# Projection's matrices laid on a diagonal, the experts' second matrix as the standing operand, and the experts' weights fetched in the projection stage

## The diff under test

It has four parts.

- In `project`, the projection's and the gate's matrices are laid twice on the diagonal of a zeroed tile of 128 rows. One matmul then serves two tiles of tokens, and the results come out in the order of the tiles, in four banks; the residual is added bank by bank.
- In `experts`, the second matrix is the standing operand and the hidden values move (224 or 112 columns). The results have channels on partitions; ScalarE adds the bias while it copies them out, and TensorE transposes them back to slots on partitions (`back`), one unit later.
- Tiles are copied by VectorE into a tile without gaps (`pack`), so that one transpose turns two of them. In VectorE's program `pack` of chunk c+1 stands after the end of chunk c-1. The PSUM tiles for turned tiles and for the second layer are one each instead of two.
- The weights of the experts live in tiles that are made before `project` and are fetched in it, behind the loads of the first two images.

```diff
-        wproj, wgate = sb("p_wproj", [2 * C, C]), sb("p_wgate", [2 * C, E])
+        wproj, wgate = sb("p_wproj", [2 * C, 2 * C]), sb("p_wgate", [2 * C, 2 * E])
...
-        HERE = NT // 4
-        COUNTS_AT = 128
+        BANK = 8
+        BANKS = [(j, min(j + BANK, NT)) for j in range(0, NT, BANK)]
+        COUNTS_AT = 256
...
+            sp.wait_ge(emptied, 2)
             for h in range(2):
-                sp.dma_start(wproj[h * C:(h + 1) * C, :], d.wproj).then_inc(loaded, 16)
-                sp.dma_start(wgate[h * C:(h + 1) * C, :], d.wgate).then_inc(loaded, 16)
+                sp.dma_start(wproj[h * C:(h + 1) * C, h * C:(h + 1) * C], d.wproj).then_inc(loaded, 16)
+                sp.dma_start(wgate[h * C:(h + 1) * C, h * E:(h + 1) * E], d.wgate).then_inc(loaded, 16)
             sp.dma_start(bproj[:, :], d.bproj.unsqueeze(0).partition_broadcast(TP)).then_inc(loaded, 16)
             sp.dma_start(bgate[:, :], d.bgate.unsqueeze(0).partition_broadcast(TP)).then_inc(loaded, 16)
             load(0)
             load(1)
+            for h in range(2):
+                sp.dma_start(k.w1[h * C:(h + 1) * C, :, :], d.w1.rearrange("e c f -> c e f")).then_inc(k.weights, 16)
+                sp.dma_start(k.b2[h * C:(h + 1) * C, :], d.b2.rearrange("e c -> c e"), allow_slow_non_contiguous=True).then_inc(k.weights, 16)
+            sp.dma_start(k.b1[:, :, :], d.b1.rearrange("e (c p) -> p e c", p=128), allow_slow_non_contiguous=True).then_inc(k.weights, 16)
+            sp.dma_start(k.w2[:, :, :, :], d.w2.rearrange("e (c p) n -> p e c n", p=128)).then_inc(k.weights, 16)
...
-                for r in range(NT // 2):
-                    for h in range(2):
-                        mm = pe.matmul(psP[:, 2 * h + r // HERE, r % HERE * C:(r % HERE + 1) * C],
-                                       yT[h * C:(h + 1) * C, r * TP:(r + 1) * TP], wproj[h * C:(h + 1) * C, :],
-                                       start=True, stop=True)
-                mm.then_inc(projected, 1)
+                for g, (j0, j1) in enumerate(BANKS):
+                    for j in range(j0, j1, 2):
+                        mm = pe.matmul(psP[:, g, (j - j0) * C:(j - j0 + 2) * C], yT[:, j // 2 * TP:(j // 2 + 1) * TP],
+                                       wproj[:, :], start=True, stop=True)
+                    mm.then_inc(projected, 1)
 
             def routed(b):
                 pe.wait_ge(normed, b + 1)
...
                 if b:
                     pe.wait_ge(tallied, b)
                 for r in range(NT // 2):
-                    for h in range(2):
-                        mm = pe.matmul(psL[h][:, r * E:(r + 1) * E], tT[h * C:(h + 1) * C, r * TP:(r + 1) * TP],
-                                       wgate[h * C:(h + 1) * C, :], start=True, stop=True)
+                    mm = pe.matmul(psL[0][:, 2 * r * E:2 * (r + 1) * E], tT[:, r * TP:(r + 1) * TP], wgate[:, :],
+                                   start=True, stop=True)
                 mm.then_inc(logits, 1)
...
-                dve.wait_ge(projected, b + 1)
-                for h in range(2):
-                    for g in range(2):
-                        mine = slice(2 * HERE * g + h, 2 * HERE * (g + 1) + h - 1, 2)
-                        dve.tensor_tensor(w[:, mine, C:2 * C], psP[:, 2 * h + g, 0:HERE * C].rearrange("p (j c) -> p j c", c=C),
-                                          xt[:, mine, :], ALU.add).then_inc(x2_made, 1)
+                for g, (j0, j1) in enumerate(BANKS):
+                    dve.wait_ge(projected, len(BANKS) * b + g + 1)
+                    dve.tensor_tensor(w[:, j0:j1, C:2 * C], psP[:, g, 0:(j1 - j0) * C].rearrange("p (j c) -> p j c", c=C),
+                                      xt[:, j0:j1, :], ALU.add).then_inc(x2_made, 1)
...
-                for h in range(2):
-                    link.after(dve.tensor_tensor(lg[:, h:NT:2, :], psL[h][:, 0:NT // 2 * E].rearrange("p (j e) -> p j e", e=E),
-                                                 bgate[:, :].unsqueeze(1).to_broadcast([TP, NT // 2, E]), ALU.add), 9)
-                link.all()
+                link.then(dve.tensor_tensor(lg[:, :, :], psL[0][:, 0:NT * E].rearrange("p (j e) -> p j e", e=E),
+                                            bgate[:, :].unsqueeze(1).to_broadcast([TP, NT, E]), ALU.add))
...
+            dve.memset(wproj[:, :], 0.0).then_inc(emptied, 1)
+            dve.memset(wgate[:, :], 0.0).then_inc(emptied, 1)
...
-        w1 = sb("e_w1", [2 * C, E, F])
-        w2 = sb("e_w2", [128, E, F // 128, C])
-        b1 = sb("e_b1", [128, E, F // 128])
-        b2 = sb("e_b2", [TP, E, C])
+        w1, w2, b1, b2 = k.w1, k.w2, k.b1, k.b2
         xg = [sb(f"e_xg{i}", [TP, XG, XW]) for i in range(3)]
         xT = [sb(f"e_xT{u}", [2 * C, HALF_WIDE]) for u in range(2)]
         hT = [sb(f"e_hT{u}", [128, 2, 2, HALF_WIDE]) for u in range(2)]
+        yT = [sb(f"e_yT{u}", [2 * C, HALF_WIDE]) for u in range(2)]
         v, lim, lim2 = (sb(x, [TP, XG, C]) for x in ("e_v", "e_lim", "e_lim2"))
         fin = sb("e_fin", [TP, XG, C], I32)
         ids = [sb(f"e_ids{u}", [TP, XG], U32) for u in range(2)]
         yo = [sb(f"e_yo{u}", [TP, XG, C]) for u in range(2)]
-        psX = [ps(f"e_psX{u}", [2 * C, 512]) for u in range(2)]
+        xs = [sb(f"e_xs{u}", [TP, XG, C]) for u in range(2)]
+        psX, psY = (ps(x, [2 * C, 512]) for x in ("e_psX", "e_psY"))
         psH = [ps(f"e_psH{u}", [128, 2, 512]) for u in range(2)]
-        psY = [ps(f"e_psY{i}", [TP, 512]) for i in range(2)]
-        loaded, turned, x_out, hid, relud, outed, y_taken, finished = (sem("e_" + x) for x in (
-            "loaded", "turned", "x_out", "hid", "relud", "outed", "y_taken", "finished"))
+        psV = [ps(f"e_psV{u}", [TP, 512]) for u in range(2)]
+        sent = [sem(f"e_sent{u}") for u in range(2)]
+        packed, turned, x_out, hid, relud, outed, y_out, backed, v_made, finished = (sem("e_" + x) for x in (
+            "packed", "turned", "x_out", "hid", "relud", "outed", "y_out", "backed", "v_made", "finished"))
         x_in = [sem(f"e_x_in{i}") for i in range(3)]
-        sent = [sem(f"e_sent{u}") for u in range(2)]
...
-            for h in range(2):
-                sp.dma_start(w1[h * C:(h + 1) * C, :, :], d.w1.rearrange("e c f -> c e f")).then_inc(loaded, 16)
-            sp.dma_start(b1[:, :, :], d.b1.rearrange("e (c p) -> p e c", p=128), allow_slow_non_contiguous=True).then_inc(loaded, 16)
-            sp.dma_start(w2[:, :, :, :], d.w2.rearrange("e (c p) n -> p e c n", p=128)).then_inc(loaded, 16)
-            sp.dma_start(b2[:, :, :].rearrange("p e n -> p (e n)"),
-                         d.b2.rearrange("(a e) n -> a (e n)", a=1).partition_broadcast(TP)).then_inc(loaded, 16)
...
-                    pe.wait_ge(x_in[c % 3], 16 * (c // 3 + 1))
-                if m >= 2:
-                    pe.wait_ge(x_out, m - 1)
+                    pe.wait_ge(packed, c + 1)
+                if m >= 1:
+                    pe.wait_ge(x_out, m)
                 for r in range(pairs):
-                    for h in range(2):
-                        mm = pe.matmul(psX[m % 2][h * C:(h + 1) * C, r * TP:(r + 1) * TP], xg[c % 3][:, first + 2 * r + h, 0:C],
-                                       k.ident[0:TP, 0:TP], start=True, stop=True)
+                    mm = pe.transpose(psX[:, r * TP:(r + 1) * TP],
+                                      xs[c % 2][:, first + 2 * r:first + 2 * r + 2, :].rearrange("p j c -> p (j c)"),
+                                      k.ident[0:TP, 0:TP])
                 mm.then_inc(turned, 1)
...
             def outputs(m):
                 c, first, pairs = place(m)
-                e = c // XC
+                e, n = c // XC, pairs * TP
                 pe.wait_ge(relud, 2 * (m + 1))
-                for g in range(2 * pairs):
-                    half, at = divmod(XG * c + first + g, XU)
-                    r, h = divmod(g, 2)
-                    if at == 0 and half >= 2:
-                        pe.wait_ge(y_taken, half - 1)
-                    for i in range(2):
-                        mm = pe.matmul(psY[half % 2][:, at * C:(at + 1) * C], hT[m % 2][:, i, h, r * TP:(r + 1) * TP],
-                                       w2[:, e, i, :], start=i == 0, stop=i == 1)
+                if m >= 1:
+                    pe.wait_ge(y_out, m)
+                for i in range(2):
+                    for h in range(2):
+                        mm = pe.matmul(psY[h * C:(h + 1) * C, 0:n], w2[:, e, i, :], hT[m % 2][:, i, h, 0:n],
+                                       start=i == 0, stop=i == 1)
                 mm.then_inc(outed, 1)
 
-            pe.wait_ge(loaded, 16 * 5)
-            for m in range(-2, UNITS):
+            def back(m):
+                c, first, pairs = place(m)
+                pe.wait_ge(y_out, m + 1)
+                if m >= 2:
+                    pe.wait_ge(v_made, m - 1)
+                for r in range(pairs):
```

(83 more changed lines are left out.)

## The computation

```python
out = (full + x_prune) @ W_proj + b_proj
x = x + out                                   # 16 x 3136 tokens of 64 channels
t = _ln_t(x)                                  # normalised over the channels
logits = t @ gate_w + gate_b                  # 64 -> 8
probs = softmax(logits); idx = argmax(probs)
pos = (cumsum(one_hot) * one_hot).sum(-1) - 1 # the token's place in its expert's buffer
buf[idx, pos] = t                             # pos < capacity
hmid = relu(einsum('ecd,edf->ecf', buf, w1) + b1[:, None, :])   # 64 -> 256
ybuf = einsum('ecf,efd->ecd', hmid, w2) + b2[:, None, :]        # 256 -> 64
y = nan_to_num(ybuf[idx, pos] * (prb * kept))
x = x + y
```

## Baseline

| what | value |
|---|---|
| median of three runs | 10730.66 us |
| the profiled execution, its own time | 10726.99 us |
| its span | 10725.3 us |
| busy: PE, DVE, ACT, POOL | 75%, 80%, 71%, 22% |
| stretch 0 to 2150 us (before attention's main part), granted clock | 0.85 |
| stretch 2150 to 9000 us, granted clock | 0.61 |
| GpSimd's scatters in `project` (448) | 474.9 us busy, 175.8 us idle before, 132.4 of it issue |
| GpSimd's scatters in `experts` (560) | 564.2 us busy, 308.3 us idle before, 160.2 of it issue, 148.0 waiting for DVE |
| first fetch of the experts' weights issued at | 9855.66 us |
| first matmul of `experts` at | 9872.13 us |
| the first two first layers of 224 columns | from 9873.83 for 1.86 us, from 9876.19 for 1.75 us |
| a chunk in steady state (e_lim at 10199.66 and at 10214.88) | 15.22 us |
| TensorE busy, 10200 to 10500 us | 300.00 of 300.00 us |

### One profiled run, no edit

The page is one execution under the profiler, slowest core; times in us unless marked ns, Lnnn a source line. Parts: engine busy times, 40 slices in busy tenths (PEclk is TensorE's granted clock), DMA queues, the critical chain, the costliest instruction groups (busy, mean ns, idle before and its releaser), DMA issues. The chain is left out here.

```text
span 10725.3 us, 166394 instructions
## 1 busy us (share of the span) xinstructions
PE 8027.7 (75%) x45265; PEld 5243.5 (49%) x45265; DVE 8630.9 (80%) x26258; ACT 7589.9 (71%) x12361; POOL 2345.1 (22%) x1944
## 2 busy tenths in 40 slices
PE   6777688857768788787788787885766787543998
PEld 6666455534434444444444444443433444443887
DVE  7888566659999999999999999998988999553333
ACT  5767222239879999999999999997977899221222
POOL 4666221210000000000000000000000000576766
PEclk9999866656556666666666666665656666555555
DMA  3332011100000000000000000000000000442111
GB/s 107 90 90 84 22 24 27 27 25 14 17 13 18 15 20 18 15 19 19 15 18 19 16 18 18 16 19 13 16 15 13 16 16 15 93 106 69 50 54 38
DMA packets 669924, 352.17 MB, mean 33 GB/s; under 512 B 587281, under 2 KB 605680, under 8 KB 665056
## 3 DMA queue, kind: packets, MB, share of 16 engines
q1 hardware_dynamic: 607920, 242.84, 10.3%
q0 software_dynamic: 58624, 60.72, 2.1%
q10 hardware_dynamic: 2384, 37.11, 0.9%
HBM read 200.20 MB, written 147.72 MB: 32 GB/s over the span
## 5 line engine op out<-in xcount | busy, mean ns | idle before, releaser
L1185 PE MATMUL a_psT<-a_qt,a_kt 74*122 74x366 bf16 x3456 | 1563.7, 452 | 777.3 <-ACT a_pT L1266 622.8
L1350 DVE MAX8 a_near<-a_below 122x8 f32<-122x219 f32 (+1 forms) x5760 | 1768.8, 373 | 0.1
L1188 PEld LDWEIGHTS a_psT<-a_weigh,a_drops 122*122 122x122 bf16 x10368 | 1579.6, 191 | 210.0 <-issue 16.3
L1266 ACT ACTIVATE a_pT<-a_psT 122x732 f32<-122x732 f32 (+1 forms) x1920 | 1372.0, 715 | 361.9 <-PE a_psT L1188 345.2
L1343 DVE SCALAR_TENSOR_TENSOR a_below<-a_s,a_te,a_signs 122x1097 f32<-122x1097 f32 x1152 | 1547.1, 1353 | 79.0 <-remote 74.8
L1274 ACT ACTIVATE a_junk<-a_s,a_aim 122x1097 bf16<-122x1097 f32 x1152 | 1377.0, 1203 | 289.3 <-DVE a_s L1417 289.3
L1188 PE MATMUL a_psT<-a_weigh,a_drops 122*122 122x122 bf16 x10368 | 1532.8, 274 | 11.4 <-issue 11.4
L1201 PE MATMUL a_psO<-a_pT,a_v 122*32 122x366 f32 x6912 | 1409.3, 701 | 0.0
L1274 ACT ACTIVATE a_signs<-a_s,a_te 122x1097 bf16<-122x1097 f32 x1152 | 1401.9, 1220 | 4.9 <-DVE a_te L1335 4.9
L1274 ACT ACTIVATE a_junk<-a_s,a_te 122x1097 bf16<-122x1097 f32 x1152 | 1387.6, 1207 | 0.0
L1515 POOL DMA_DIRECT2D a_dst<-o x15 | 13.8, 918 | 6118.9 <-DMA o<-a_o 6118.9
(11 more groups left out here) (375 smaller groups left out, 14383.3 us busy)
## 6 DMA issues: line engine op xcount, KB each, us to landing
xbuf<-r_blank ACTq DMA_DIRECT2D x16, 1990.6 KB
e_xg<-xbuf SPq DMA_DIRECT2D x56, 568.8 KB, 4.1
r_bc<-pr SPq DMA_DIRECT2D x16, 1372.0 KB, 7.1
a_k<-kT SPq DMA_DIRECT2D x384, 51.5 KB
a_q<-qT SPq DMA_DIRECT2D x384, 51.5 KB
a_kt<-kT SPq DMA_DIRECT2D x384, 51.5 KB
a_qt<-qT SPq DMA_DIRECT2D x384, 51.5 KB
r_xt<-in_x SPq DMA_DIRECT2D x16, 784.0 KB
```

The lines of the kernel that those rows point to most:

```text
L1185: pe.matmul(out[:, x, 0:CW], kt[q][:, u * QP:(u + 1) * QP], qt[q][:, c * CW:(c + 1) * CW], start=True, stop=False)
L1188: mm = pe.matmul(out[:, x, t * QP:(t + 1) * QP], drops[:, c * CT + t, u * QP:(u + 1) * QP], weigh[:, :], start=False, stop=t == CT - 1)
L1266: act.activation(pT[j % RING][:, 0:w, :], psT[(q + j) % 2][:, 0:w, 0:CW], ACT.Exp).then_inc(exped, 1)
L1350: mx = dve.max(near[:, t, g, :], below[t % 3][:, EDGES[g]:EDGES[g + 1]])
```

## Forecast, written ahead of the run

The prediction took TensorE, with its new wait, to bound the experts stage at 14.7 us a chunk: 30 us saved over 56 chunks, plus 8 us from fetching weights early, giving 10,693 us, range 10,580 to 10,845.

## Measured

The edit saved 0.7% of the run time.

The changed kernel took 10661.87 us (median of seven runs, 10652.59 to 10675.17) beside 10743.8 us before (seven runs, 10694.36 to 10758.42): a ratio of 0.993, with a 95% interval of 0.9913 to 0.9948. The profiled execution spans 10655.2 us (before 10725.3), 70.1 us less.

A forecast was written before the change was run, and what follows sets the result against it.

The forecast's parts named there:

- The new wait: Experts stage: TensorE idles 5.1 us in every chunk until VectorE copies the next chunk into its packed tile behind the clamp.
- TensorE's work: Experts stage: 12.1 us of TensorE work a chunk at clock 0.50; with a partly risen clock and the wait, 14.7 us.
- The reason given for the clock: Experts stage: wide matmuls put together raise TensorE's clock from 0.50 part of the way into most chunks, falling in the wait.
- The bound behind TensorE: Experts stage: if the clock stays high, GpSimd's scatters bound the chunk at 12.7 us, and the time is about 10,580 us.
- The number of chunks: Experts stage: a saving of 0.53 us in each of 56 chunks, 30 us in all.
- The early fetch: Start of the experts stage: fetching weights early removes 8 us of issues ahead of the first chunk's load.
- The projection: Projection stage: it stays with GpSimd's scatters and gains nothing.
- The strongest way to a slower kernel: Experts stage: clock stays at 0.50, each chunk takes 17.2 us, time 10,833 us; slower overall was given 0.35.

## Afterwards

### Why the prediction was right in its direction, and short in its size

The main cause: with the change TensorE's clock rose in the experts stage (0.75 instead of 0.50 between 10200 and 10500 us), and the chunk of 1,120 slots fell from 15.22 to 13.68 us. There it stands at two limits that lie close together: TensorE's work and its new wait for VectorE (8.96 and 4.72 us), and GpSimd's scatters, which follow each other with no gap but their issue. A higher clock suffices for a gain of this size without the new matmuls. When the kernel before was given four more wide matmuls in each chunk and nothing else, its clock rose to 0.85, its chunk fell to 13.55 us, and it took 10668 us beside 10735: the same gain, with more work on the busiest engine and the old second layer. With the old experts stage and the rest of the change the clock was back at 0.50 and the kernel took 10727 us beside 10735.

Without the rise the new matmuls would not have paid for the new wait. This is an estimate from rows of the changed kernel at its lower clock, counted from the start of one group of matmuls to the start of the next: the first layer took 1.80 us for a wide unit and 1.13 for the narrow one, the second layer 1.69 for a wide unit, and the transposes of a chunk some 2.7 together. With the narrow second layer put at 1.13 as well, two wide units and a narrow one come to about 11.9 us of TensorE's work in a chunk, and with the wait of 4.72 to about 16.6 us, more than the 15.22 of before.

Point by point, with 10,693 us predicted and 10,662 measured (the predicted saving was 38 us, the measured one 82 us by the medians and 70 by the two profiled executions):

- *The new wait.* The prediction read from the program that TensorE would wait 5.1 us a chunk for the packed tile, the copy of the next chunk that VectorE makes behind its clamp. It waits 4.72. This was right, and it alone made a slower kernel possible.
- *TensorE's work.* It was put at 12.1 us a chunk at 0.50, with the clock rising part of the way in, 14.7 us a chunk in all, which leaves 9.6 us of work beside the wait of 5.1. The 12.1 agrees with the estimate above. The rise came, and the fall in the wait, but the rise gave back more: 13.68 less 4.72 leaves 9.0 us of work. This is the term that was mis-sized: the chunk came out 1.0 us shorter than predicted, 0.6 of it in the work and 0.4 in the wait.
- *The reason given for the clock.* The prediction said that it rises since wide matmuls now stand side by side, and took this from the two wide first layers at the start of the stage before. Those were not side by side: a turn of 0.64 us lay between them (the row below). With the same instructions ordered so that transposes part every first layer from a second, the clock was still 0.71 and the experts stage as long (808.3 us from the projection's last scatter to the end, against 808.0). So that reason falls, and that the clock rose all the same was, by this reason, luck. What exactly makes the chip grant the upper clock stays open.

```profile
9875.62 0.64 PE L1872 MATMUL e_psX<-ident,e_xg 112*64 112x112 f32 x4
```

- *The bound behind TensorE.* GpSimd was named at 12.7 us a chunk, and only for a clock that stays high. GpSimd was nearly at its limit already: its work and issue are 756.6 of the stage's 790.5 us. With the packed tile made earlier the chunk was 13.3 us, VectorE began to wait for the scatters (225.7 us in 51 waits) and the stretch from the last scatter of the projection to the end shrank by 15 us in the profiled execution, the median not at all (10668.7 us). With the clamp left out as well, in one run, the chunk was 12.86 us. So the scatters cost 13.5 us a chunk in this kernel (756.6 over 56), not 12.7, because VectorE's chain beside them makes some of them up to 1.5 us long instead of 0.94.
- *The number of chunks.* The saving was reckoned over 56 chunks at 15.22 us. But the kernel before had run its first 30 us or so of the stage at a clock of 1.00, so its stage took 853.2 us with all of its filling and its tail; 56 times the 1.54 us of steady difference would be 86 us, and the stage gained 62.7. This error went the other way and hid a part of the one above.
- *The early fetch.* 8 us were predicted and 10.9 measured. With the old experts stage and the rest of the change the stretch from the projection's last scatter to the end was 11.8 us shorter in the profiled execution; the kernel took 0.9982 times as long as before (0.9962 to 1.0002), so the medians do not settle it.
- *The projection.* It was to gain nothing from the diagonal matrices, with GpSimd's scatters as its pace, and it gained nothing: 679.6 us before and 679.1 after. The scatters and their issue fill 607.3 us of the first and 609.8 of the second.

The strongest way to a slower kernel, the clock staying at 0.50 with the new wait on top (10,833 us), did not happen; that such a kernel would be slower rests on the estimate of 16.6 us above, since no run held the clock of the changed kernel down. The Trainium skill, "TensorE: Matmul & The Clock Gate", in the section "What's actually happening", says that the clock follows how busy TensorE has lately been. By the busy time of the profile this case does not bear that out: 300.00 busy us of 300 came with 0.50, and 195.93 of 300 with 0.75.

### What to carry to other kernels

A TensorE that is busy all the time at a clock of 0.50 need not be at its limit: look for a stretch of the same stage at 1.00 (here the first 30 us), and see what the next engine would allow before counting a gain. When the bound moves to GpSimd's indirect DMAs, VectorE's operations beside them can be part of their price (here 0.94 us for a scatter alone and up to 1.53 beside them). And a wait that a change adds can be nearly free when the next bound lies at the same time: moving the copy that TensorE waits 4.72 us a chunk for gained 15 us in one profiled execution and nothing in the median. That edit shortened TensorE's wait only in part, and VectorE then waited for the scatters.

### What was not expected of the hardware

- The clock can stay low under full load. The kernel before ran at 1.00 from about 9880 to 9912 us, fell after one wait of 1.83 us for a load, and stayed at 0.50 for the remaining 780 us though TensorE never paused. The same 16 instructions took 1.79 us ahead of that wait and 3.25 behind it (the rows below). With four more wide matmuls a chunk the clock was 0.85 on average, though TensorE waited for loads 28 times between 9900 and 10600 us, 47.9 us in all.

```profile
9905.70 1.79 PE L1899 MATMUL e_psY<-e_w,e_hT 128*112 128x64 f32 x16
...
9914.75 0.60 PE L1872 MATMUL e_psX<-ident,e_xg 112*64 112x112 f32 x8 [1.83 <-DMA e_xg<-xbuf]
...
9916.41 3.25 PE L1899 MATMUL e_psY<-e_w,e_hT 128*112 128x64 f32 x16
```

- A scatter of 112 rows on GpSimd takes 0.94 us alone, and 1.36 to 1.53 us beside VectorE's operations on two tiles of 112x640. The Trainium skill, "GPSIMD Engine Reference", section "1. Specifications", says that GpSimd shares its SBUF interfaces with VectorE, with contention among others beside VectorE instructions with two SBUF inputs; the run without the clamp agrees in so far as the long scatters went with the operations; that the shared interface is the reason, no run here shows.
